# Two of three self-attentions of a decoder kernel rebuilt around split operands in 32-row slots

## The edit

The queries and keys of the two attentions are split into a high part in the type f32r and the remainder, also f32r. Selection matmuls place, for each group, the 8 values of each head in a slot of 32 rows: (high, high, low) for the queries and (high, low, high) for the keys, so that one matmul over the slot sums the three products. GpSimd makes one copy of the keys per head in which the other slots are zero, and in which two spare rows of the slot are one. The scores are computed with queries as the stationary operand, only for the row maxima. The negated maxima, split in two parts, are transposed and added to the spare rows of the query slots. The scores are then computed again, keys stationary, so that they come out transposed and with the maximum already subtracted; ScalarE takes the exponential of a whole bank without a bias or a sum. The transposes of the probabilities and their copies are gone. The weighted sums carry the sum of the probabilities in a ninth column of the values; each group's result is transposed back to tokens, divided there by that sum, packed to 128 values, and turned once more per sequence. The projection is one pass. The output bias is added on GpSimd to x or z. The third self-attention is left as it was. In the loop, `it` is the group, and each engine's order is fixed at 2 groups' distance (LAG) between the two score computations.

```diff
+SHIFT = 3 * HD
+LAG = 8
+SCORE_BANKS = (2, 1, 0)
+Q_HIGH, Q_LOW, K_HIGH, K_LOW = range(4)
+PARTS = [(Q_HIGH, 0), (Q_HIGH, 1), (Q_LOW, 2), (K_HIGH, 0), (K_LOW, 1), (K_HIGH, 2)]
...
+        att0 = Slotted("att0", True, 0)
+        att1 = Slotted("att1", False, 1)
...
+                def fill_slots(group):
+                    tokens = slice(group // G * T, (group // G + 1) * T)
+                    if group:
+                        a.wait(pe, "slots_ready", group)
+                    a.wait(pe, "low_ready", 4 if group >= 2 * G else 2)
+                    for k in range(2):
+                        out = bank[7][:, k * T:(k + 1) * T]
+                        mm(out, sel[:, 2 * k, group % G, :], qk_high[:, k, tokens], start=True, stop=False)
+                        last = mm(out, sel[:, 2 * k + 1, group % G, :], qk_low[:, k, tokens], start=False, stop=True)
+                    last.then_inc(a.shared["slots_psum"], 1)
...
+                def scores(n):
+                    a.wait(pe, "kz_ready", n + 1)
+                    if n == 2:
+                        a.wait(pe, "v_ready", 2)
+                    if n >= 3:
+                        a.wait(pe, "max_ready", n - 2)
+                    out, held, keys_of = bank[SCORE_BANKS[n % 3]], slots[:, n // HG % 3, 0:T], kz[:, n % (4 * HG), :]
+                    for u in range(2):
+                        keys = P if a.causal and u == 0 else T
+                        last = mm(out[:, u * T:u * T + keys], held[:, u * P:(u + 1) * P], keys_of[:, 0:keys],
+                                  start=True, stop=not a.causal)
+                        if a.causal:
+                            last = mm(out[:, u * T + keys - P:u * T + keys], identb[:, :], causalb[:, :], start=False, stop=True)
+                    last.then_inc(a.shared["score_psum"], 1)
...
+                def shifted(m):
+                    group = m // HG
+                    if m % HG == 0:
+                        a.wait(pe, "qs_ready", group + 1)
+                    if m == 0:
+                        a.wait(pe, "low_ready", 4)
+                    if m >= 2:
+                        a.wait(pe, "exp_done", m - 1)
+                    out, keys_of, queries = bank[3 + m % 2], kz[:, m % (4 * HG), :], qs[:, group % 2, :]
+                    for k in range(2):
+                        later = P if a.causal and k else 0
+                        at = k * T
+                        last = mm(out[:, at:at + T - later], keys_of[:, k * P:(k + 1) * P], queries[:, later:T],
+                                  start=True, stop=not a.causal)
+                        if a.causal:
+                            last = mm(out[:, at:at + P], causalb[:, :], identb[:, :], start=False, stop=True)
+                    last.then_inc(a.shared["st_psum"], 1)
...
+                def weighted(group):
+                    a.wait(pe, "exp_done", HG * group + HG)
+                    if group == 0:
+                        a.wait(pe, "v_ready", 2)
+                    else:
+                        a.wait(pe, "yraw_ready", group)
+                    a.wait(pe, "qs_ready", min(group + 2, H))
+                    for k in range(2):
+                        later = P if a.causal and k else 0
+                        for j in range(HG):
+                            last = mm(bank[5][ROWS * j:ROWS * j + HD + 1, later:T],
+                                      v_all[:, group // G * 2 + k, group % G * HG + j, :],
+                                      sT[:, group % 2 * HG + j, k * T:(k + 1) * T - later], start=(k == 0), stop=(k == 1))
+                    last.then_inc(a.shared["w_psum"], 1)
...
+                def maxima_turned(group):
+                    a.wait(pe, "nm_ready", group + 1)
+                    if group >= 2:
+                        a.wait(pe, "yraw_ready", group - 1)
+                    if group:
+                        a.wait(pe, "qs_ready", group)
+                    for u in range(2):
+                        last = transpose(bank[5][:, T + u * P:T + (u + 1) * P], nmt[:, group % 2, u, :], ident)
+                    last.then_inc(a.shared["mT_psum"], 1)
+                def back_to_tokens(group):
+                    a.wait(pe, "yraw_ready", group + 1)
+                    if group:
+                        a.wait(pe, "y_ready", group)
+                    if group >= G:
+                        a.wait(pe, "yT_ready", group // G)
+                    for u in range(2):
+                        last = transpose(bank[6][:, u * P:(u + 1) * P], yraw[:, group % 2, u * P:(u + 1) * P], ident)
+                    last.then_inc(a.shared["back_psum"], 1)
...
+                def project(h):
+                    a.wait(pe, "yT_ready", 2 * h + 2)
+                    for t in range(4 * h, 4 * h + 4):
+                        last = mm(bank[h][:, (t % 4) * P:(t % 4 + 1) * P], yTp[:, t * P:(t + 1) * P], wp[:, 0:D],
+                                  start=True, stop=True)
+                    last.then_inc(a.out_psum, 1)
...
+                for it in range(H + 4):
+                    for j in range(HG):
+                        n = HG * it + j
+                        if it < H:
+                            scores(n)
+                        if LAG <= n < LAG + H * HG:
+                            shifted(n - LAG)
+                        if j == 0 and 0 <= it - 3 < H:
+                            weighted(it - 3)
+                        if j == 1 and it >= 7 and (it - 7) % G == 0:
+                            result_turned((it - 7) // G)
+                        if j == 1 and it == 1 and aside:
+                            a.wait(pe, "v_ready", 1)
+                            aside()
+                        if j == 2 and 0 <= it - 1 < H:
+                            maxima_turned(it - 1)
+                        if j == 2 and 0 <= it - 3 < H:
+                            if it == 3 and aside:
+                                pe.wait_ge(prep_dve, 2)
+                            back_to_tokens(it - 3)
+                        if j == 3 and it + 2 < H:
+                            fill_slots(it + 2)
+                        if j == 3 and it == H:
+                            a.wait(pe, "max_ready", H * HG)
+                            project(0)
+                project(1)
...
+                def high(h, k):
+                    a.wait(act, "qkv_psum", 3 * h + k + 1)
+                    activation(qk_high[:, k, h * BANK:(h + 1) * BANK], bank[2 + 2 * k + h][:, :], ACT.Identity,
+                               bias=(bias_q, bias_k)[k]).then_inc(a.shared["high_ready"], 1)
...
+                def empty_slots(group):
+                    a.wait(act, "slots_psum", group + 1)
+                    if group >= 3:
+                        a.wait(act, "score_psum", HG * (group - 2))
+                        a.wait(act, "kz_ready", HG * (group - 2))
+                        a.wait(act, "qs_ready", group - 2)
+                    activation(slots[:, group % 3, :], bank[7][:, :], ACT.Copy).then_inc(a.shared["slots_ready"], 1)
...
+                def exponentials(m):
+                    group = m // HG
+                    a.wait(act, "st_psum", m + 1)
+                    if m % HG == 0 and group >= 2:
+                        a.wait(act, "w_psum", group - 1)
+                    cols = T + P if a.causal else 2 * T
+                    activation(sT[:, group % 2 * HG + m % HG, 0:cols], bank[3 + m % 2][:, 0:cols], ACT.Exp, scale=HD ** -0.5)\
+                        .then_inc(a.shared["exp_done"], 1)
...
+                def empty_weighted(group):
+                    a.wait(act, "w_psum", group + 1)
+                    if group >= 2:
+                        a.wait(act, "back_psum", group - 1)
+                    activation(yraw[:, group % 2, :], bank[5][:, 0:T], ACT.Copy).then_inc(a.shared["yraw_ready"], 1)
...
+                def low(h, k):
+                    a.wait(dve, "high_ready", 2 * h + k + 1)
+                    tokens = slice(h * BANK, (h + 1) * BANK)
+                    v.scalar_tensor_tensor(qk_low[:, k, tokens], bank[2 + 2 * k + h][:, :], (bias_q, bias_k)[k],
+                                           qk_high[:, k, tokens].bitcast(f32), ALU.add, ALU.subtract).then_inc(a.shared["low_ready"], 1)
...
+                def maxima(n):
+                    group, j = n // HG, n % HG
+                    a.wait(dve, "score_psum", n + 1)
+                    if j == 0 and group >= 2:
+                        a.wait(dve, "nm_ready", group - 1)
+                    scores = bank[SCORE_BANKS[n % 3]]
+                    if a.causal:
+                        v.tensor_reduce(nm[:, group % 2, 0, j:j + 1], scores[:, 0:P], AX.X, ALU.max, negate=True)
+                        last = v.tensor_reduce(nm[:, group % 2, 1, j:j + 1], scores[:, T:2 * T], AX.X, ALU.max, negate=True)
+                    else:
+                        last = v.tensor_reduce(nm[:, group % 2, :, j], scores.rearrange("p (u k) -> p u k", u=2), AX.X,
```

(124 more changed lines are left out.)

109 lines of the change are left out of this document (80 added, 29 removed).

## The computation

```python
# first self-attention (weights with a low-rank addition)
qkv = lora_linear(x, w_attn, b_attn, la_attn, lb_attn)
att = jnp.einsum('bhqd,bhkd->bhqk', q, k) * (1.0 / np.sqrt(HD))
att = jnp.where(causal[None, None], att, -jnp.inf)
att = jax.nn.softmax(att, axis=-1)
y = jnp.einsum('bhqk,bhkd->bhqd', att, v)
return lora_linear(y, w_proj, b_proj, la_proj, lb_proj)
...
# second one, at the head of the feed-forward part
scores = jnp.einsum('bqhd,bkhd->bhqk', q, k) / jnp.sqrt(jnp.float32(dh))
attn = jax.nn.softmax(scores, axis=-1)
ctx = jnp.einsum('bhqk,bkhd->bqhd', attn, v).reshape(b, s, d)
x = x + ctx @ Wo + bo
```

## Where the time went without the edit

| | before |
|---|---|
| time, median of 3 runs | 980.98 us (980.31 to 981.02) |
| profiled execution, span | 978.4 us |
| PE (TensorE matmul) busy | 897.3 us, 92%, 6712 instructions |
| PEld (TensorE weight load) busy | 735.8 us, 75% |
| DVE (VectorE) busy | 619.6 us, 63% |
| ACT (ScalarE) busy | 527.0 us, 54% |
| POOL (GpSimd) busy | 239.5 us, 24% |
| chain that ended last, by engine | PE 75%, ACT 7%, DVE 7%, issue 5%, POOL 3%, DMA 2% |

### One profiled run, no edit

How to read it: one execution, slowest core, us unless ns; L and a number is a source line. 1 busy time by engine, 2 the same in 40 slices (tenths; PEclk the granted TensorE clock), 3 DMA queues, 4 the chain that set the end, 5 groups by cost and what they waited for, 6 DMA issues and landing times.

```text
span 978.4 us, 21520 instructions
## 1 busy us (share of the span) xinstructions
PE 897.3 (92%) x6712; PEld 735.8 (75%) x6712; DVE 619.6 (63%) x1689; ACT 527.0 (54%) x1526; POOL 239.5 (24%) x457
## 2 busy tenths in 40 slices
PE   5899988999999999999999979999799788888688
PEld 3677767888888888888888857777689466666565
DVE  4788756666666666665556168888553666766474
ACT  2577745555555555555555146776436286666241
POOL 3444320000000000000000143332147287776210
PEclk9999999999999999999999989999989899999996
DMA  7000000000000000000000210000312000000000
GB/s 278 1 0 1 0 1 1 2 1 1 0 0 0 0 0 0 0 0 0 0 0 0 73 38 1 0 0 0 108 28 53 25 2 0 0 0 0 22 1 22
DMA packets 9399, 16.15 MB, mean 17 GB/s; under 512 B 816, under 2 KB 5040, under 8 KB 8976
## 3 DMA queue, kind: packets, MB, share of 16 engines
q1 hardware_dynamic: 8400, 13.68, 4.1%
q0 software_dynamic: 960, 1.97, 0.9%
HBM read 13.61 MB, written 2.03 MB: 16 GB/s over the span
## 4 chain that ended last, share of the span: by engine, by line
PE 75%; ACT 7%; DVE 7%; issue 5%; POOL 3%; DMA 2%; ACTq 1%; DVEq 1%; POOLq 0%; SPq 0%
PE psum L549 10%; PE psum L681 9%; PE psum L693 9%; PE psum L661 5%; PE psum L569 5%; PE psum L663 5%; PE psum L662 4%; PE psum L653 4%; ACT arena L1048 4%; PE psum L646 3%; PE psum L587 3%; PE psum L621 2%; PE psum L762 1%; PE psum L593 1%; PE psum L529 1%
## 5 line engine op out<-in xcount | busy, mean ns | idle before, releaser
L1489 DVE TENSOR_REDUCE xnegmax<-psum 128x1 f32<-128x768 f32 x128 | 122.4, 956 | 138.8 <-PE psum L663 138.6
L1152 ACT ACTIVATE arena<-psum,xnegmax 128x768 f32<-128x768 f32 x128 | 115.4, 902 | 138.7 <-DVE xnegmax L1489 97.5
L549 PE MATMUL psum<-arena 128*128 (+2 forms) x768 | 185.9, 357 | 0.9 <-ACT arena L1051 0.4
L1836 POOL TENSOR_TENSOR arena<-arena,pack_a 128x256 f32 (+1 forms) x192 | 117.1, 612 | 136.8 <-PE psum L549 63.3
L1051 ACT ACTIVATE arena<-psum,arena 128x256 f32<-128x256 f32 (+1 forms) x256 | 112.1, 444 | 61.2 <-DVE arena L1359 27.9
L549 PEld LDWEIGHTS psum<-arena 128*128 128x128 f32 x768 | 121.7, 191 | 8.9 <-issue 2.6
L569 PE MATMUL psum<-pack_a,arena 128*128 128x128 f32 x704 | 109.3, 276 | 19.9 <-ACT arena L1058 14.0
L569 PEld LDWEIGHTS psum<-pack_a,arena 128*128 128x128 f32 x704 | 79.9, 141 | 39.7 <-ACT arena L1058 15.6
L681 PE MATMUL psum<-pack_a,arena 128*128 128x128 f32 x768 | 106.8, 275 | 0.2 <-ACT arena L1143 0.2
L661 PE MATMUL psum<-kv_high,xq_high 128*128 128x384 f32 x256 | 100.8, 394 | 3.3 <-DVE xq_low L1478 1.7
L1882 POOL COPY acur<-A_all 128x128 f32 (+1 forms) x18 | 5.2, 293 | 387.2 <-PE psum L646 387.2
(11 more groups left out here) (284 smaller groups left out, 1607.5 us busy)
## 6 DMA issues: line engine op xcount, KB each, us to landing
w1all<-in_w SPq DMA_DIRECT2D x1, 2048.0 KB, 9.6
arena<-in_w SPq DMA_DIRECT2D x1, 2048.0 KB, 9.6
pack_v<-in_pack_v SPq DMA_DIRECT2D x1, 1088.0 KB, 9.7
pack_l<-in_pack_l SPq DMA_DIRECT2D x1, 1079.5 KB, 13.0
pack_q<-in_pack_q SPq DMA_DIRECT2D x1, 1024.0 KB, 7.5
pack_f<-in_pack_f SPq DMA_DIRECT2D x1, 684.0 KB, 10.9
pack_a<-in_pack_a SPq DMA_DIRECT2D x1, 649.0 KB, 6.0
pack_b<-in_pack_b SPq DMA_DIRECT2D x1, 578.0 KB, 9.3
```

Of the source, the lines that this page charges most:

```text
L549: last = mm(bank[j][:, u * T:u * T + keys], qm[:, j, u * P:(u + 1) * P], kT[:, bass.ds(b * T, keys)], start=True, stop=not a.causal)
L1152: activation(xprob[:, u % 2, half * KEYS:(half + 1) * KEYS].rearrange("p (c w) -> p c w", c=2), src, ACT.Exp, bias=xnegmax[:, u % 2, half: ...
L1489: v.tensor_reduce(xnegmax[:, u % 2, half:half + 1], banks_pair(half), AX.XY, ALU.max, negate=True)\
L1836: pool.tensor_tensor(qm[:, j, :], qT[:, bass.ds(b * T, T)], headmask[:, bass.ds(g * HG + j, 1)].broadcast_to([P, T]), ALU.mult)\
```

## Measured

The edit saved 3.7% of the run time.

| | before | after |
|---|---|---|
| time, median | 980.64 us | 944.24 us (939.21 to 950.35) |
| ratio, with 95% interval | | 0.9631 (0.9588 to 0.9675) |
| profiled execution, span | 978.4 us | 939.7 us |
| PE busy, instructions | 897.3 us, 6712 | 847.7 us, 6498 |
| DVE, ACT, POOL busy | 619.6, 527.0, 239.5 us | 561.1, 480.4, 256.1 us |

The changed kernel's executions spread wider than those of the kernel before, and the spread goes with the mean granted clock that each reports: 941.6 and 939.2 us at 0.970 and 0.968, 950.4 and 946.9 us at 0.954 and 0.960.

A forecast was written before the change was run, and what follows sets the result against it. The prediction took TensorE to bound both attentions. Second attention -30 us, first -24, projection -10 and deeper pipeline +14 gave -50 us, about 930 us, with 900 to 958 us in 8 of 10 cases.

The forecast's parts named there:

- TensorE bounds both attentions: Both attentions before the change: TensorE is busy 105.0 of 111.3 us and 114.3 of 116.0 us.
- An f32r matmul of 256 columns costs 0.12 us: Added TensorE work: 20 such matmuls a group, 2.4 us, taken from 384-column ones at 0.18 us each.
- A group of the second attention costs 4.7 us, 16 x 1.9 us less: Second attention: 6.6 us a group before, TensorE needs about 4.0, 4.7 expected; -30 us in all.
- little slack: Second attention: ScalarE near 3.5 us, VectorE 3.5, GpSimd 3.0 a group, close to TensorE's 4.0, with hand-offs in fixed order.
- A causal group costs 4.2 us of TensorE and 4.7 us in all, 16 x 1.5 us less: First attention, masks added: TensorE about 4.2 us a group, 4.7 expected; -24 us in all.
- The single-pass projection: Projection: 3.57 us a half becomes 0.9, over four halves, -10 us.
- the deeper pipeline: Both attentions: two groups more to fill and drain add 7 us to each, +14 us.
- Sum: Whole kernel: -30, -24, -10 and +14 us, together -50 us, about 930 us.
- The strongest way to slower: Group hand-offs: engines in fixed order wait for each other; 7.2 us a group, kernel about 1000 us; slower 0.06.

The follow-up runs named there:

- the fastest kernel: Single 384-column mask matmul, earlier ScalarE copy and VectorE's scaling first in the second prologue, together, against the changed kernel: 920.88 us, ratio to before 0.9394.

## Review

### Why the prediction was right, and where its sum was off

The forecast was a clearly faster kernel, 930 us with a range of 900 to 958, and it took 944.2 us. The main cause of the gain is that the float32 score matmuls gave way to single-pass ones on the engine that bounds both attentions. Two float32 score matmuls of 256 columns took 0.86 us; two f32r ones take 0.24 us. So even computed twice, with four matmuls more to fill the slots, the scores cost less than once before: 20 x 0.12 = 2.4 us a group in place of 3.4. With the first computation of the second attention put back to float32 alone, a group took 6.57 us instead of 4.70, against 6.6 before the change, and the kernel 970.98 us: all that the second attention had gained was gone, although the transposes of the probabilities and their copies stayed away.

The transposes were work of TensorE too, sixteen a group at 0.11 us, in the chain of the kernel before:

```profile
682.99 0.87 PE psum L569 x8
```

That is about 1.7 us a group, and it roughly paid for the second computation and the slots (12 x 0.12 = 1.4 us). What freed VectorE and ScalarE is worth nothing by itself here, with 6.57 us a group. It may still have been needed: VectorE was busy 90.4 us in the second attention before, 5.7 us for each of 16 groups by this estimate, so that a group of 4.70 us would hardly have been possible with the copies left in. No run tried f32r scores with the copies kept.

Step by step:

- *TensorE bounds both attentions.* Right. After the change it does so in the first; in the second it worked about 4.0 us of each 4.70.
- *An f32r matmul of 256 columns costs 0.12 us.* Right: 0.12 us from start to start in the second attention.
- *A group of the second attention costs 4.7 us, 16 x 1.9 us less.* Right in size, 4.70 us, in part by luck. It was made of 4.0 us of work, as forecast, and one wait: TensorE's transposes of the maxima go into the bank of the weighted sums, whose copy stood behind an exponential in ScalarE's order. With that copy moved ahead a group took 3.98 us. The "little slack" of the other engines that the forecast gave as the reason was not the reason: the order was.
- *A causal group costs 4.2 us of TensorE and 4.7 us in all, 16 x 1.5 us less.* This is the step that failed. It measured 5.46 us, of which 5.23 us were left when the wait was taken out. The forecast added 0.2 us for sixteen masks, and no more than their own columns can be in that. A matmul of 128 columns takes about 0.06 us (half of the 0.12), less than the load of a 128 x 128 f32r operand for the matmul behind it, and each mask was followed by such a load. Masks twice as wide cost nothing (5.46 us a group still); without any masks one head's two score matmuls, of 128 and 256 columns, took 0.23 us, the same as two of 256, and a group 4.24 us. One mask of 384 columns, with no short matmul ahead of a large load, took those two matmuls and their masks from 0.44 to 0.35 us and the group to 5.03 us, with more columns in all. The same copy in ScalarE's order cost this attention another 0.23 us a group. The step had a second fault: a saving of 1.5 us down to 4.7 puts a group before at 6.2 us, which is the longer of two distances that alternated; the mean was 5.95. So the term was 16 x 0.49 = 7.8 us instead of 24.
- *The single-pass projection saves 10 us, and the deeper pipeline costs 14 us.* The projection came as forecast: 0.89 us in place of 3.57 for a first half, 1.16 in place of 3.84 for a second, about 10.7 us over both attentions. The pipeline cost less. Counted as the forecast counts, with 16 groups at the usual distance (-7.8 and -30.4 us) and the projection, the attentions' -41.2 us leave +7.7 us for it. In that, the start of the first attention no longer holds TensorE 3.4 us for VectorE, which had stood behind work for a later stage there. In the second attention it is 1.2 us longer to the first weighted sums than before; with VectorE's scaling of the second half moved ahead, it took 2.9 us less.
- *Sum.* Forecast -22 us for the first and -28 us for the second; measured -16.0 and -25.2, and 2.4 us given back in the rest of the kernel, probably by the clock: it was granted at 0.94 in 120 to 150 us, behind the first attention, and at 1.00 in the same stages before the change (136 to 166 us). That is 38.7 us between the two profiled executions and 36.4 us between the medians. The causal groups were 16 us short of the forecast; the sum missed by only 11 us because the pipeline had been put some 6 us too dear, which is luck.
- *The strongest way to slower*, hand-offs that take a group to 7.2 us, did not happen, but it named the right kind of thing. A hand-off did cost 0.7 us of each group in the second attention and 0.23 us in the first, and neither profile named it: one wait stood as "issue", the other under the modelled end of a matmul.

The operand load is in the Trainium skill too. Its page "TensorE: Matmul & The Clock Gate", section "LDWEIGHTS (loading the stationary operand)", gives the number of columns over 1.2 as nanoseconds, which is 107 for 128 columns. The same page, section "Step-by-step: what each phase is for", says that the next operand's load runs while the matmul before it does. The trace agrees: where 256-column matmuls cover the loads they start 0.12 us apart, and a 128-column one in their place saves nothing. Of the busy share, its page "Perfetto Trace Analysis", section "Identifying the Most-Contended Engine", says that TensorE's matmul busy time doesn't tell how close a kernel is to its limit; the trace agrees here, since TensorE was busy 54.73 of 55.00 us in a stretch where each group still held a wait of 0.2 us.

### What to carry to other kernels

Price a TensorE stage by pairs: in these traces each matmul cost the longer of its own columns and the load of the next operand. A 128-column matmul ahead of a 128 x 128 f32r load cost about as much as a 256-column one, 0.12 us. Put the long matmul where the load is, and merge short ones even at the price of more columns.
Where two engines share a bank, look at where the copy that frees it stands in its engine's order; one line moved was worth 13 us over the groups of both attentions here (3.9 and 9.2), a third of the whole rewrite.
Take the cost of a loop step over many steps before using it in a sum, since alternate steps can differ. Take the gain of an edit over the loop that it touches, too: the place where a loop ends also moves with what lies ahead of it, here by 1.7 us between two executions of the same code.

### What the runs showed that was not expected

- A wait can hide in an engine that is shown busy. Matmul rows overlap (a 128-column bf16 one lasts 0.23 us in the profile and lets the next start after 0.04 us), so a gap of 0.2 us between starts does not show as idle. Starts have to be compared with those of a place without a wait.
- In six of the eight changed kernels, that of this document among them, the executions spread over 8.5 to 11.8 us, with mean granted clocks from 0.952 to 0.970; in the other two it was 2.0 us (VectorE's scaling first) and 0.8 us (the first computation in float32), and the kernel before spread over 4.3 us in 11 executions. The profiled execution of the fastest kernel took 928.5 us, the fastest one 918.5: in the former the granted clock stood at 0.50 from 897 us to the end, in stages that the edits don't touch. Why the clock falls in some executions there and not in others was not found.
